# Small loads, the decay's chain and the first casts reordered in a retention layer with a feed-forward network

### What does this kernel compute?

```python
q = (x @ Wq).reshape(B, S, H, Dh)
v = (x @ Wv).reshape(B, S, H, Dh)
lam = jax.nn.sigmoid(beta)[None, :, None]
def step(prev, vt):
    new = lam * prev + vt
    return (new, new)
_, rest = jax.lax.scan(step, v_t[0], v_t[1:])
y = (q * states).reshape(B, S, D)
y = (y - mu) * jax.lax.rsqrt(var + LN_EPS) * ln_g + ln_b
y = y * jax.nn.silu(x @ Wg)
x = _layernorm(x + y @ Wo)
gate, up = jnp.split(x @ w_gate_up.T, 2, axis=-1)
x = _layernorm(x + (silu(gate) * up) @ w_down.T)
```

### What does the change do?

Four small loads (`lam`, `cfl`, `lng`, `lnb`) are issued by SyncE only when 64 bank groups of the start-up are done (the third block's second side). ScalarE's Sigmoid and Ln move behind its copies of the first block, and its Exp behind the first two bank copies of the next stage; VectorE's `wr` and `wred` move behind its sums of the start-up. The weight half of the first two rows is cast by ScalarE, which first runs a small Copy, and the token half by VectorE, with semaphores of their own. In row 0 TensorE takes the four banks of the first token half, then the four of the second.

```diff
@@ -186,13 +186,13 @@
 
     s_iota, s_fsc = sem("s_iota"), sem("s_fsc")
 
-    s_pact = sem("s_pact")
+    s_castw, s_pact, s_table = sem("s_castw"), sem("s_pact"), sem("s_table")
     s_lam, s_ll, s_wexp, s_qev, s_col = sem("s_lam"), sem("s_ll"), sem("s_wexp"), sem("s_qev"), sem("s_col")
     s_sq, s_mu, s_std, s_aff, s_gsil = sem("s_sq"), sem("s_mu"), sem("s_std"), sem("s_aff"), sem("s_gsil")
     s_std2, s_xb, s_fsil = sem("s_std2"), sem("s_xb"), sem("s_fsil")
     s_fsq, s_fstd, s_on2 = sem("s_fsq"), sem("s_fstd"), sem("s_on2")
 
-    s_warm, s_cast, s_pdve = sem("s_warm"), sem("s_cast"), sem("s_pdve")
+    s_warm, s_castx, s_pdve = sem("s_warm"), sem("s_cast"), sem("s_pdve")
     s_x0, s_wmul, s_wred, s_e, s_scan = sem("s_x0"), sem("s_wmul"), sem("s_wred"), sem("s_e"), sem("s_scan")
     s_y, s_s1, s_s2, s_msq, s_var = sem("s_y"), sem("s_s1"), sem("s_s2"), sem("s_msq"), sem("s_var")
     s_rstd, s_ln1, s_ar, s_a, s_y2 = sem("s_rstd"), sem("s_ln1"), sem("s_ar"), sem("s_a"), sem("s_y2")
@@ -213,6 +213,7 @@
     def _(sy):
         for k in range(2):
             sy.dma_start(x_f[:, k * TOK:(k + 1) * TOK], x_t[:, k * TOK:(k + 1) * TOK]).then_inc(d_h[k], 16)
+        sy.wait_ge(s_st, 64)
         sy.dma_start(lam[:, :], AP(beta16.tensor, 0, [[0, 128], [1, H]])).then_inc(d_small, 16)
         sy.dma_start(cfl[:, :], AP(cflag.tensor, 0, [[0, 128], [1, 1]])).then_inc(d_small, 16)
         sy.dma_start(lng[:, :], lng_col).then_inc(d_small, 16)
@@ -358,11 +359,14 @@
         for b in range(3):
             for k in range(*BLOCKS[b]):
                 if b == 0:
-                    t.wait_ge(s_cast, 3 * k + 3)
+                    t.wait_ge(s_castw, k + 1)
+                    t.wait_ge(s_castx, 2 * k + 1)
                 for i, (k0, k1) in enumerate(SIDE0[b]):
                     if k == k0:
                         t.wait_ge(d_st[b][i], 32)
-                for g in range(8):
+                for g in ([0, 2, 4, 6, 1, 3, 5, 7] if k == 0 else range(8)):
+                    if b == 0 and g == 1:
+                        t.wait_ge(s_castx, 2 * k + 2)
                     if k == BLOCKS[b][0]:
                         startup_bank(b, 0, g)
                     mm = startup_mm(b, 0, g, k)
@@ -563,20 +567,28 @@
     def _(sc):
         for k in range(2):
             sc.dma_start(w_f[:, k * 512:(k + 1) * 512], wq0[:, k * 512:(k + 1) * 512]).then_inc(d_h[k], 16)
-        sc.wait_ge(d_small, 64)
-        sc.activation(lam[:, :], lam[:, :], AF.Sigmoid).then_inc(s_lam, 1)
-        sc.wait_ge(s_lam, 1)
-        sc.activation(ll[:, :], lam[:, :], AF.Ln).then_inc(s_ll, 1)
+
+        sc.wait_ge(s_warm, 1)
+        sc.activation(junk[:, 512:513], warm[:, 0:1], AF.Copy).then_inc(s_table, 1)
+        for k in range(2):
+            sc.wait_ge(d_h[k], 32)
+            sc.activation(ring[:, k * 512:(k + 1) * 512], w_f[:, k * 512:(k + 1) * 512],
+                          AF.Copy).then_inc(s_castw, 1)
 
         for side in range(3):
             for g in range(1, 8, 2):
                 sc.wait_ge(s_st, 8 * side + g + 1)
                 pt, _, off = part_of(side, g)
                 sc.activation(pt[:, off:off + NT], P[g][:, :], AF.Copy).then_inc(s_pact, 1)
-        sc.wait_ge(s_wmul, 1)
-        sc.activation(wr[:, :], wr[:, :], AF.Exp).then_inc(s_wexp, 1)
+        sc.wait_ge(d_small, 64)
+        sc.activation(lam[:, :], lam[:, :], AF.Sigmoid).then_inc(s_lam, 1)
+        sc.wait_ge(s_lam, 1)
+        sc.activation(ll[:, :], lam[:, :], AF.Ln).then_inc(s_ll, 1)
 
         for g in range(8):
+            if g == 2:
+                sc.wait_ge(s_wmul, 1)
+                sc.activation(wr[:, :], wr[:, :], AF.Exp).then_inc(s_wexp, 1)
             dt, n2 = 12 + g // 2, g % 2
             sc.wait_ge(s_grp, g + 1)
             sc.activation(act_k(dt, n2), as_chunks(P[bank_of(g)], 512, 0, 4), AF.Copy).then_inc(s_qev, 1)
@@ -701,24 +713,15 @@
 
         for k in range(2):
             v.wait_ge(d_h[k], 32)
-            v.tensor_copy(ring[:, k * 512:(k + 1) * 512], w_f[:, k * 512:(k + 1) * 512]).then_inc(s_cast, 1)
             for n2 in range(2):
                 o = k * TOK + n2 * NT
-                v.tensor_copy(xT[:, o:o + NT], x_f[:, o:o + NT]).then_inc(s_cast, 1)
+                v.tensor_copy(xT[:, o:o + NT], x_f[:, o:o + NT]).then_inc(s_castx, 1)
 
         for side in range(3):
             for g in range(0, 8, 2):
                 v.wait_ge(s_st, 8 * side + g + 1)
                 pt, _, off = part_of(side, g)
                 v.tensor_copy(pt[:, off:off + NT], P[g][:, :]).then_inc(s_pdve, 1)
-
-        v.wait_ge(s_ll, 1)
-        v.wait_ge(s_iota, 1)
-        for c in range(NCH):
-            op = v.tensor_scalar_mul(wr[:, c * H:(c + 1) * H], ll[:, :], rcol[:, c:c + 1])
-        op.then_inc(s_wmul, 1)
-        v.wait_ge(s_wexp, 1)
-        v.tensor_scalar_mul(wred[:, :], wr[:, :], cfl[:, 0:1]).then_inc(s_wred, 1)
 
         for b in range(1, 3):
             for side in range(3):
@@ -736,10 +739,18 @@
                         v.wait_ge(s_pdve, sum_count(1, side, g))
                         v.tensor_add(act_k(4 * side + g // 2, g % 2), as_chunks(P[g], NT, 0, 4),
                                      as_chunks(pt, width, off, 4)).then_inc(s_pdve, 1)
+
+        v.wait_ge(s_ll, 1)
+        v.wait_ge(s_iota, 1)
+        for c in range(NCH):
+            op = v.tensor_scalar_mul(wr[:, c * H:(c + 1) * H], ll[:, :], rcol[:, c:c + 1])
+        op.then_inc(s_wmul, 1)
+        v.wait_ge(s_wexp, 1)
+        v.tensor_scalar_mul(wred[:, :], wr[:, :], cfl[:, 0:1]).then_inc(s_wred, 1)
         for d in d_st:
             for piece in d:
                 v.wait_ge(piece, 32)
-        v.wait_ge(s_cast, 6)
+        v.wait_ge(s_castx, 4)
         v.tensor_copy(x0s[:, :], AP(xT, 0, [[KT * TOK, 128], [TOK, KT]])).then_inc(s_x0, 1)
 
         v.wait_ge(s_x0, 1)
```

### What did one profiled run look like?

The page is one execution under the profiler, slowest core; times in us unless marked ns, Lnnn a source line. Parts: engine busy times, 40 slices in busy tenths (PEclk is TensorE's granted clock), DMA queues, the critical chain, the costliest instruction groups (busy, mean ns, idle before and its releaser), DMA issues.

```text
span 1809.6 us, 21152 instructions; the slowest of 8 cores (1802.7 to 1809.6 us)
## 1 busy us (share of the span) xinstructions
PE 1784.2 (99%) x8350; PEld 809.6 (45%) x8350; DVE 544.4 (30%) x800; ACT 211.2 (12%) x342; POOL 99.6 (6%) x196
## 2 busy tenths in 40 slices
PE   6999999999999999999999999999999999999998
PEld 2444444444444444444444444444444444444443
DVE  2516868545301111221111221112211112211136
ACT  2001125311100000000000000000000000000025
POOL 3011111000000000000000000000000000000000
PEclk8999999999999999999999999999999999999999
DMA  9799676283156433344433443333444334435304
GB/s 152 128 168 163 107 121 107 74 209 60 35 93 117 93 70 70 72 84 89 83 70 70 83 81 70 70 70 73 85 87 82 70 71 85 78 70 104 60 24 164
DMA packets 49280, 165.76 MB, mean 92 GB/s; under 512 B 20768, under 2 KB 21024, under 8 KB 35872
## 3 DMA queue, kind: packets, MB, share of 16 engines
q0 software_dynamic: 26784, 141.83, 43.5%
q1 hardware_dynamic: 20960, 18.64, 3.7%
q10 hardware_dynamic: 1440, 3.93, 0.6%
HBM read 293.63 MB, written 8.39 MB: 167 GB/s over the span
## 4 chain that ended last, share of the span: by engine, by line
PE 98%; DMA 1%; SPq 0%; ACT 0%; issue 0%; DVE 0%; DVEq 0%; ACTq 0%
PE p L496 24%; PE p L505 24%; PE p L512 21%; PE p L383 14%; PE p L456 6%; PE p L345 5%; PE p L557 3%; DMA lnb<-lnb_col 1%; PE p L414 0%; PE p L451 0%; PE p L450 0%; SPq L218 0%; ACT L567 0%; SPq L217 0%; ACT acc L692 0%
## 5 line engine op out<-in xcount | busy, mean ns | idle before, releaser
L496 PE MATMUL p<-act,gu 128*128 128x512 bf16 x2048 | 462.9, 379 | 0.0
L505 PE MATMUL p<-act,gu 128*128 128x512 bf16 x2048 | 462.9, 379 | 0.0
L512 PE MATMUL p<-wd_s,hbuf 128*128 128x512 bf16 x1792 | 395.9, 379 | 0.0
L862 DVE TENSOR_TENSOR hbuf<-sil,p 128x512 bf16<-128x512 f32 x128 | 88.1, 688 | 789.4 <-PE p L505 788.9
L496 PEld LDWEIGHTS p<-act,gu 128*128 128x128 bf16 x2048 | 200.4, 98 | 241.6
L505 PEld LDWEIGHTS p<-act,gu 128*128 128x128 bf16 x2048 | 200.3, 98 | 241.7
L512 PEld LDWEIGHTS p<-wd_s,hbuf 128*128 128x128 bf16 x1792 | 175.3, 98 | 211.4
L383 PE MATMUL p<-xT,ring 128*128 128x512 bf16 x1152 | 249.3, 379 | 0.0
L848 DVE TENSOR_TENSOR acc<-acc,p 128x512 f32<-128x512 f32 x224 | 154.1, 688 | 233.4 <-PE p L512 233.4
L665 ACT ACTIVATE sil<-p 128x512 f32<-128x512 f32 x128 | 76.4, 597 | 1178.3 <-PE p L496 1178.3
L383 PEld LDWEIGHTS p<-xT,ring 128*128 128x128 bf16 x1152 | 112.7, 98 | 136.3 <-issue 1.1
(11 more groups left out here) (92 smaller groups left out, 489.9 us busy)
## 6 DMA issues: line engine op xcount, KB each, us to landing
gu<-wgu POOLq DMA_DIRECT2D x64, 1024.0 KB, 8.9
wd_s<-wd POOLq DMA_DIRECT2D x31, 1024.0 KB, 14.0
ring<-wpan POOLq DMA_DIRECT2D x36, 512.0 KB, 6.1
wo_s<-wo POOLq DMA_DIRECT2D x16, 512.0 KB, 7.8
acc<-x_loc SPq DMA_DIRECT2D x8, 1024.0 KB, 11.3
xcar<-x_car POOLq DMA_DIRECT2D x8, 512.0 KB, 23.2
out_loc<-acc ACTq DMA_DIRECT2D x8, 416.0 KB, 4.1
xT<-x_t POOLq DMA_DIRECT2D x6, 512.0 KB, 34.3
```

Of the source, the lines that this page charges most:

```text
L496: mm = t.matmul(gb[:, :], gu[:, off + k * 128:off + (k + 1) * 128], AP(act, n2 * 4 * D + k * 128, [[NCH * D, 128], [D, 4], [1, 128]]), sta ...
L505: mm = t.matmul(ub[:, :], gu[:, off + D + k * 128:off + D + (k + 1) * 128], AP(act, n2 * 4 * D + k * 128, [[NCH * D, 128], [D, 4], [1, 128]]),
L512: return t.matmul(P[4 + q % 4][:, :], hbuf[:, hoff:hoff + 128], rhs, start=(kk == 0), stop=(kk == WP - 1))
L862: v.tensor_mul(hbuf[:, off:off + NT], sil[:, (u % 2) * NT:(u % 2 + 1) * NT], P[2 + u % 2][:, :]).then_inc(s_fh, 1)
```

### How long did it take before?

| | before |
|---|---|
| time, median of 3 runs | 1811.29 us |
| the profiled execution: time, span | 1811.44 us, 1809.6 us |
| spans of the 8 cores | 1802.7 to 1809.6 us |
| TensorE busy | 1784.2 us, 99% |
| VectorE, ScalarE, GpSimd busy | 30%, 12%, 6% |

### Did it help?

The edit saved 0.74% of the run time.

| | before | after |
|---|---|---|
| time, median | 1811.78 us (6 runs) | 1798.35 us (6 runs) |
| ratio, 95% interval | | 0.9926, 0.991 to 0.9942 |
| the profiled execution: time, span | 1811.44 us, 1809.6 us | 1798.50 us, 1796.9 us |
| spans of the 8 cores | 1802.7 to 1809.6 us | 1792.5 to 1796.9 us |
| start of the carried state's matmuls, latest core | 137.65 us (core 3) | 122.65 us (core 4) |

The kernel became 0.74% faster, about 13.4 us. In some executions, whatever the kernel, the cores of one die or of both ran at a lower clock and took up to some 2190 us; the ratios leave these out (the medians do not), and of a profile taken in one only the other die's cores are read.

The account below looks back on a forecast made before the run. TensorE was taken to set the time (99% of the span). From 1811.3 us: minus 13.3 (hole), 2.5 (low clock) and 0.4 (casts), plus 1.8 (load wait), gives 1797 us; range 1793.0 to 1803.0, chance 0.95 of same (within 2%).

Parts of the forecast that it names:

- The hole and the low clock behind it: Start-up: TensorE's 13.26 us stand for ScalarE's first bank copy goes, and 43 matmuls at granted 0.79 regain 2.5 us.
- A wait of 1.8 us for the loads of rows 5 and 6: Start-up: rows 5 and 6 land near 28 us, TensorE reaches row 5 near 26.5 us, so it waits about 1.8 us.
- The casts, 0.4 us: Row 1's weight cast moves from VectorE, where it held the first matmul back 0.43 us, to ScalarE: about 0.4 us gained.
- The chain late but not last: Decay's chain: small loads issued near 80 us, chain ends near 110 us, before the matmuls needing it at about 123 us.
- the danger that the forecast named: Small loads land over 25 us later than reckoned, TensorE waits for decay's weights: about 1815 us; chance of slower 0.02.

Follow-up runs that it names:

- the second one of the changed kernel: The changed kernel as it is, run again on another chip beside the run with the wait alone put back: 1797.45 us, ratio 0.9925 to the kernel before.

### Why was the prediction right, and where its sum was off?

The forecast was 1797.0 us (1793 to 1803), within 2%; the kernel took 1798.35 us. The main cause is the one named: ScalarE's copies of PSUM banks stood in its program behind a wait for four small loads, and TensorE stood up to 13.3 us for the first copy. With the decay's chain alone moved behind the copies the kernel took 1801.5 us, 0.9949 of the time before: 9.2 of the 13.4 us. With the small loads at the start and the chain and the casts as in the change, the kernel took 0.9949 as well; with that one wait put ahead of the copies again, and neither Sigmoid nor Ln there, 0.9981, so the wait alone costs 5.8 us. With the chain at its old places as well it took 0.9989.

- **The hole and the low clock behind it, 13.3 + 2.5 us.** Right. On core 3, the slowest before, the matmuls of the carried state start at 121.55 instead of 137.65 us, 16.1 us earlier; the hole, the clock and the 0.4 us for the casts make 16.2. The granted clock of the stretch from 28.5 to 40 us rose from 0.79 to 1.00. The Trainium skill, in "TensorE: Matmul & The Clock Gate", part 1, calls the throttled state the default that activity lifts; the trace agrees, with 0.50 granted on core 3 between 21 and 27 us, while TensorE stood, and 1.00 there once nothing stopped it.
- **The slowest core sets the time, and it changed.** The sum took core 3's hole for the kernel's. Before, the holes were 5.6 to 13.3 us by core, and the cores reached the carried state between 129.9 and 137.7 us; after, between 120.4 and 122.7 us. The new slowest core, core 0, gained 14.4 us up to there and came 0.75 us later than core 3.
- **A wait of 1.8 us for the loads of rows 5 and 6.** This step failed. It took their landing (28 us) from the old trace, in which the small loads still shared the queues, though the same change moves them away. With the small loads at the end of the start-up the queues ran at 142 and 166 GB/s between 12 and 18 us on a core that had 66 and 84 before, its 256 KB loads of x landed 26.3 us after their issue (median) instead of 30.7, and no core waited more than 0.5 us for a load. With the small loads alone put back to the start, TensorE waited 1.2 to 4.4 us on five cores and the kernel took 1801.65 us. So moving the loads most likely makes the rest of the gain: 0.9949 against 0.9925, some 4 us, or 0.9949 against 0.9936, some 2 us, with the old casts; in both the intervals overlap, and the waits in the traces are the stronger sign. Not every core loses: the cores go by pairs of neighbours (0 and 1, 2 and 3, and so on), and with the small loads first a core that fell to 63 to 73 GB/s between 12 and 15 us stood beside a neighbour at 165 to 194. The slowest core sets the time. The Trainium skill, in "DMA: Bandwidth & Descriptors", section "Why small descriptors are slow (HBM only)", names a fixed cost of each packet. The small loads do bring such packets: 738 of under 512 B in the first 20 us on core 2 before, 160 after. No run here shows that their fixed cost makes the slow stretch, and it does not tell why cores with the same loads had up to 194 GB/s.
- **The casts, 0.4 us.** Not settled. With the old casts put back into the changed kernel the latest core's start-up was 0.9 us longer and the ratio some 2 us higher; the casts alone gave 0.9989, 2 us; with the small loads first they gave nothing (0.9949 with and without). At intervals of 0.1 to 0.2% these are no more than a hint of a small gain.
- **The chain late but not last.** Right: the decay's weights were ready at 102.9 us and needed at 122.3 us, a margin of 19.4 us; the danger that the forecast named, small loads so late that TensorE waits for the weights, did not come near.
- **What the sum did not have.** The slowest core gained 14.4 us up to the carried state and only 11.7 us by its end. After the 128 narrow matmuls its clock fell: 49 matmuls took 12.41 us where 10.74 is usual, 1.7 us. The other 1.0 us lies behind the last matmul: from the issue of the last store of the result to the end of the span it took 4.7 us, before 3.6. Four cores of the kernel before had 4.5 to 5.0 there too, so this does not come from the change alone. The wait that did not come (1.8 us) and what the sum lacked (the switch to core 0, 0.75 us, and these 2.7 us) partly cancelled. That the sum came within 1.4 us is in part luck: without its wrong wait it would have said 1795.2 us.

### What carries over to other kernels?

In a program with strict order on each engine, look for the wait for something small and late that stands ahead of work another engine needs soon: here a wait on four loads of 8 KB and less, with two short activations behind it, held TensorE for up to 13.3 us. When a change also moves transfers, do not take landing times from the old trace for the new one. With eight cores the time is the slowest core's, so read each core's hole; what levels the cores wins less than the worst hole.

### What did the runs show of the hardware?

After the 128 narrow matmuls (16 columns each) of the carried state the granted clock fell to its lower level, 1.2 GHz, on cores 0, 1 and 4 of the changed kernel, though TensorE had hardly stopped. Windows of core 0 (busy with counts; PEclk is third from the end), then of core 3, which kept 1.00:

```profile
122.00:124.00 2.00, 2.00 (x76) 1.88 (x75) 0.00 (x0) 0.60 (x1) 1.06 (x2) 1.00 1.04 168
124.00:126.00 2.00, 1.92 (x62) 1.62 (x60) 0.36 (x3) 0.04 (x1) 0.00 (x0) 0.89 1.02 174
126.00:128.00 2.00, 2.00 (x6) 0.76 (x5) 2.00 (x15) 0.24 (x1) 0.00 (x0) 0.50 1.03 164
128.00:130.00 2.00, 2.00 (x8) 0.79 (x7) 0.00 (x0) 0.00 (x0) 0.00 (x0) 0.76 1.01 176
```

```profile
124.00:126.00 2.00, 2.00 (x38) 1.29 (x35) 1.11 (x8) 0.27 (x1) 0.00 (x0) 1.00 0.97 164
126.00:128.00 2.00, 2.00 (x11) 0.90 (x10) 1.25 (x9) 0.00 (x0) 0.00 (x0) 1.00 1.05 174
```

The chain of core 0 shows what it costs, 1.7 us for 49 matmuls:

```profile
125.60 12.41 PE p L387 x49
...
138.07 10.74 PE p L387 x49
```

In the profiled execution before no core showed this, with the casts alone none, and in the second one of the changed kernel none; with the chain alone moved three did (cores 0, 2 and 7), with the small loads first one (core 4) and with the old casts one (core 3). The kernel before runs the same 128 narrow matmuls without it, so they alone do not decide it; what does was not tried. Since the time is the slowest core's, one core that has it is enough. The narrow matmuls themselves take 3.22 us for 128, to a few hundredths on every core, 25 ns each; the Trainium skill gives the same floor for short matmuls in "TensorE: Matmul & The Clock Gate", part 1.

The landing of the small loads scatters by core from run to run: before, the last of them took 12.7 us from its issue on core 7 and 19.9 us on core 4, and the four cores with the late landing (19.3 to 19.9 us) are those whose bulk loads were slow too, one in each pair of neighbours; the other four had 12.7 to 14.6 us. What sets which core of a pair it is was not tried.
